# Cosine attention of a language-model tower: queries multiplied from PSUM with the rectifier in the same step, biases added in bf16 parts

## Chip, cores and metric

One Trainium2 chip, one core. The time is device microseconds of one execution of the whole program; the kernel before was timed in three runs. The profile is of one more execution.

## What is computed

A two-layer tower over 8 sequences of 512 tokens with 256 features: token embedding, top-k attention, a mixture of experts, then the stage that the change is about, and a block-sparse feed-forward layer, each on a layer norm of the residual. The stage in question, cut to what matters (`query` is the normed residual, 8 x 512 rows of 256; in the reference's own axes L = 8 and N = 512, so that attention runs over the 8 sequences at each of the 512 positions, 16 heads of 16):

```python
qn = _ln(query, g1, b1)
q = relu(_phm(qn, qA, qS, qb))
k = relu(_phm(query, kA, kS, kb))
v = _phm(query, vA, vS, vb)
q_ = concatenate([q * s, q * c]); k_ = concatenate([k * s, k * c])   # s, c: sine and cosine of the sequence number
kv = einsum('nld,nlm->ndm', k_, v)
z = 1 / maximum(einsum('nld,nd->nl', q_, k_.sum(axis=1)), 1e-6)
attn = einsum('nld,ndm->nlm', q_, kv) * z
out = _ln(attn + qn, g2, b2)
return _phm(out, oA, oS, ob) + out
```

`_phm(x, A, S, b)` is `x @ W + b`, with W put together from Kronecker products of A and S. The biases qb, kb and vb are not zero. The kernel uses q_l . k_j * cos(angle_l - angle_j) as the weight between sequences l and j.

## The kernel before

The program is a row of stages, each a block in which the engines run their own instruction lists and wait for each other by semaphores. Weights W of the stage (`W_phm`) and the bias rows (`phm_bias`, one partition) are made ready in the mixture of experts before it: SyncE loads the parts (`load_phm`, L1173), and POOL (GpSimd) builds W in four portions (`build_phm`, L1187) between its other duties.

*Mixture of experts* (`moe`, L1204). 39 groups of 256 token rows pass through: SyncE loads a group's rows, TensorE transposes them and multiplies them by the group's expert (L1343, L1356), VectorE copies the transposed rows (L1523 to L1525) and scales the result (L1537), and POOL scatters it to `moe_out` (L1406) and fetches the weights of the group four ahead (L1390). POOL's list is in order: for group k the fetch for k + 4, then a wait for the scaled result, then two scatters, and behind groups 5, 11, 17 and 23 one portion of `build_phm`. VectorE's copy for group k (L1521) waits for the scatter of group k - 4, its scaling (L1535) for that of group k - 2.

*Cosine attention* (`cos_attention`, L1568), after two layer norms. The 512 positions are four row blocks (`it`) of 128; a tile n is block it = n // 8 of sequence l = n % 8. Per tile TensorE makes three projections: query, key and value (L1602), each two f32 products over the 256 input features and one product of a row of ones with the f32 bias row (L1606). ScalarE takes query and key out of PSUM with the rectifier, into `cos_q` and `cos_k` (L1641), and the value with a copy (L1650). The key buffer is double, by row block; those of queries and values are single.

VectorE runs `score` (L1674) for each query l of a row block: the product with all eight keys at once (L1677, 128 x 2048), the sum over the 16 features of a head (L1680), the cosines (L1683), the sum over the sequences (L1685), its lower limit and reciprocal (L1687, L1689) and the division (L1691). POOL then multiplies all eight value tiles by these weights, a mix (L1665), TensorE sums the eight by products with the identity (L1629), and VectorE adds the sum to the rows (`collect`, L1698) two queries later, with the moments for the next layer norm (L176) between. The weights `cos_a` and the mixes are double buffers, by the parity of l.

The order is written out by hand. TensorE: the queries and keys of row block 0 (8 tiles), then per row block the eight values, and for each l the query and key of the next row block and the sum of l:

```python
for n in range(BATCH):
    queries_keys(n)
for it in range(SEQ_TILES):
    for n in range(it * BATCH, (it + 1) * BATCH):
        ...
        projection(2, psV[:, n % 2, 0:D], m.xT, n).then_inc(s["v_made"], 1)
    for n in range(it * BATCH, (it + 1) * BATCH):
        if it < SEQ_TILES - 1:
            queries_keys(n + BATCH)
        pe.wait_ge(s["mixed"], START + n + 1)
```

At the end of a row block VectorE collects the last two sums, so it waits for the last mix and the last sum. ScalarE may overwrite the values only when all mixes of the row block are done (L1647), so the next block's first mix waits for TensorE's eight value projections. VectorE enters a row block when all its keys and queries have been kept (L1703). A query's buffer is written again when the query has been scored (L1638).

## Time and profile before

| What | us |
|---|---|
| median of 3 timed runs | 3720.59 (3716.67 to 3755.13) |
| the profiled execution | 3715.57 |
| its span on the core | 3713.6 |
| mixture of experts, loop over groups | about 2430 to 2740 |
| cosine attention, the block of L1593 | 2853 to 3221 |
| VectorE's waits in that block, largest | 32.6 for the first keys, 32.0 in five waits for sums |

Times in the trace count from the span's start. In a timeline row the first number is the start and the second the duration in us; in brackets stands how long the engine was idle before it and what ended that. PE is TensorE's products, PEld its weight loads, DVE VectorE, ACT ScalarE, POOL GpSimd, SP SyncE. An f32 product is two rows (two passes), a bf16 one is one. Where a row of a tile or a source gives three durations they are the least, the median and the most, in ns.

### The profile page before, as it was taken

How to read it: one execution, taken by the hardware profiler on the slowest of the kernel's cores; microseconds unless marked ns; L12 is line 12 of the kernel's file. 1: busy time of each engine (PE TensorE's matmuls, PEld its weight loads, DVE VectorE, ACT ScalarE, POOL GpSimd, SP SyncE). 2: the span in 40 equal slices, each digit the busy share in tenths (PEclk: the TensorE clock that was granted, in tenths of full speed). 3: DMA queues.
4: the chain of work that ended last, by engine and by line, in shares of the span. 5: the costliest groups of instructions: out<-in, count | busy, mean ns of one | idle time of the engine just before them, and what ended most of it. 6: DMA issues, size and time to landing. Idle time of an engine off the chain costs nothing. (4 is left out here: it accounts for less than half of the span.)

```text
span 3713.6 us, 51398 instructions
## 1 busy us (share of the span) xinstructions
PE 2861.4 (77%) x12967; PEld 1664.4 (45%) x13104; DVE 2430.7 (65%) x8229; ACT 1720.0 (46%) x4285; POOL 471.4 (13%) x630
## 2 busy tenths in 40 slices
PE   4277577777777877777777756889996888597999
PEld 2145233333333333333333335678884666355455
DVE  1244599998998999899999955212246788833211
ACT  1121488788778888878888811112222110001111
POOL 3011000000000000000000000636510334200000
PEclk9777588787878788878888876799996998756999
DMA  5722201101101100110110021256630000000000
GB/s 98 149 98 90 77 17 33 31 18 33 32 17 33 32 26 23 33 30 19 32 32 21 7 83 47 101 167 210 221 129 1 1 1 1 0 0 24 12 11 23
DMA packets 130271, 186.68 MB, mean 50 GB/s; under 512 B 22603, under 2 KB 98587, under 8 KB 124844
## 3 DMA queue, kind: packets, MB, share of 16 engines
q1 hardware_dynamic: 116507, 124.87, 12.3%
q0 software_dynamic: 13456, 58.89, 4.8%
q14 instruction: 258, 2.11, 0.2%
q8 instruction: 50, 0.82, 0.1%
HBM read 126.65 MB, written 68.32 MB: 53 GB/s over the span
## 5 line engine op out<-in xcount | busy, mean ns | idle before, releaser
L687 ACT ACTIVATE sgn<-X,nthr 128x512 bf16<-128x512 f32 x1024 | 722.9, 707 | 113.9 <-DVE nthr L886 112.1
L551 PE MATMUL psS_at<-k_ring,q_ring 128*128 (+1 forms) x959 | 431.7, 502 | 228.8 <-DVE Z L1001 115.9
L551 PEld LDWEIGHTS psS_at<-k_ring,q_ring 128*128 (+1 forms) x1024 | 106.9, 109 | 647.8 <-issue 555.2
L694 ACT ACTIVATE PT<-psT_at 128x512 f32<-128x512 f32 x512 | 291.1, 590 | 216.1 <-PE psT_at L603 209.1
L795 DVE TENSOR_SCALAR_CACHE_REDUCE X<-psS_at 128x512 f32<-128x512 f32 x512 | 336.9, 687 | 50.0 <-PE psS_at L551 36.6
L687 ACT ACTIVATE sgn<-X,thr 128x512 bf16<-128x512 f32 x512 | 363.0, 712 | 13.8 <-DVE X L795 12.3
L788 DVE TENSOR_SCALAR_CACHE_REDUCE M<-X,thr 128x512 bf16<-128x512 f32 x512 | 360.1, 742 | 0.0
L579 PE MATMUL psS_at<-M,push 128*128 128x512 bf16 x512 | 234.2, 457 | 138.0 <-DVE Z L960 137.4
L597 PE MATMUL psT_at<-turn,Z 128*128 128x128 bf16 x2048 | 249.9, 258 | 38.7 <-ACT PT L694 18.3
L597 PEld LDWEIGHTS psT_at<-turn,Z 128*128 128x128 bf16 x2048 | 193.7, 118 | 171.7 <-issue 93.6
L600 PE MATMUL psT_at<-maxT,pick 24*128 24x128 bf16 x2048 | 239.9, 248 | 0.0
L615 PE MATMUL psO_at<-PT,v_now 128*32 128x512 f32 x1024 | 237.7, 606 | 0.2
L748 POOL TENSOR_TENSOR low<-floor,top 128x8 f32<-128x8 f32 x64 | 12.9, 202 | 1597.4 <-DVE X L795 1597.4
L603 PE MATMUL psT_at<-q_ring,k_ring 128*128 (+1 forms) x448 | 205.8, 459 | 0.0
L1629 PE MATMUL psSum_cos<-cos_mix,ident 128*128 128x256 f32 x512 | 149.1, 456 | 60.2 <-POOL cos_mix L1665 60.2
L687 ACT ACTIVATION_READ_ACCUMULATOR sgn<-X,nthr 128x1 f32 x1024 | 191.0, 186 | 0.0
L1001 DVE MATCH_REPLACE8 Z<-best,psS_at 128x512 bf16<-128x512 f32 x256 | 174.3, 681 | 0.0
L960 DVE MATCH_REPLACE8 Z<-best,psS_at 128x512 bf16<-128x512 f32 x256 | 171.3, 681 | 0.0
L1665 POOL TENSOR_TENSOR cos_mix<-cos_v,cos_a 128x2048 f32<-128x2048 f32 x32 | 125.4, 3921 | 352.7 <-DVE cos_a L1691 288.6
L1383 ACT ACTIVATE hidden<-psH_moe,ring_w 128x256 f32<-128x256 f32 x156 | 65.5, 471 | 224.4 <-PE psH_moe L1343 224.4
L600 PEld LDWEIGHTS psT_at<-maxT,pick 24*128 24x128 bf16 x2048 | 135.3, 105 | 72.1 <-issue 39.9
L1677 DVE TENSOR_TENSOR cos_prod<-cos_q,cos_k 128x2048 f32<-128x2048 f32 x32 | 135.2, 4224 | 34.8 <-ACT cos_k L1641 32.6
(351 smaller groups left out, 5173.9 us busy)
## 6 DMA issues: line engine op xcount, KB each, us to landing
q_ring<-q_parts SPq DMA_DIRECT2D x256, 64.0 KB, 2.4
k_ring<-k_parts SPq DMA_DIRECT2D x256, 64.0 KB, 2.3
moe_in<-empty_row SPq DMA_DIRECT2D x1, 10062.0 KB
group_rows<-moe_in SPq DMA_DIRECT2D x39, 258.0 KB, 5.2
v_rows<-v_stage SPq DMA_DIRECT2D x8, 1024.0 KB, 4.3
v_now<-v_rows SPq DMA_DIRECT2D x32, 256.0 KB, 3.8
moe_rows<-moe_out SPq DMA_DIRECT2D x8, 1024.0 KB, 8.1
q_parts<-parts SPq DMA_DIRECT2D x16, 384.0 KB, 2.6
```

Source lines behind the costliest of these rows:

```text
L551: return nc.tensor.matmul(psS[:, i, :], flat(ring[0][:, bass.ds(r, 1), i * P:(i + 1) * P]), flat(ring[1][:, bass.ds(r, 1), :]), start=True ...
L579: nc.tensor.matmul(psS[:, i, :], push[:], M[:, ST * u + i, :], start=False, stop=True).then_inc(s["pushed"], 1)
L597: nc.tensor.matmul(out[:, i * P:(i + 1) * P], Z[:, u, i, j * P:(j + 1) * P], turn[:], start=(i == 0), stop=False, skip_group_check=True)
L600: nc.tensor.matmul(out[:, i * P:(i + 1) * P], pick[LO:LO + PARTS, ST * u + i, :], maxT[LO:LO + PARTS, par, :], start=False, stop=False, sk ...
L603: nc.tensor.matmul(out, flat(ring[1][:, bass.ds(r, 1), j * P:(j + 1) * P]), flat(ring[0][:, bass.ds(r, 1), :]), start=False, stop=True, sk ...
L615: mm = nc.tensor.matmul(psO[at:at + 2 * HD, :], v_now[:, 2 * par + u, j, :], PT[:, u, j, :], start=(j == 0), stop=(j == ST - 1), skip_grou ...
L687: nc.scalar.activation(sgn[:, 1 if which else 0, ST * u + i, :], X[:, held, ST * u + i, :], ACT.Sign, bias=bias, accum_out=cnt[:, which, S ...
L694: nc.scalar.activation(PT[:, u, j, :], psT[:, j % 2, :], ACT.Exp).then_inc(s["exped"], 1)
L788: nc.vector.tensor_scalar(M[:, at, :], X[:, held, at, :], thr[:, at:at + 1], float(KEEP), ALU.is_gt, ALU.subtract, accum_out=need[:, at:at ...
L795: nc.vector.tensor_scalar(X[:, held, at, :], psS[:, i, :], 1.0, None, ALU.mult, ALU.max, accum_out=top[:, par, at:at + 1]).then_inc(s["cop ...
L960: nc.vector.match_replace(Z[:, 0, i, :], best[:, i, :], psS[:, i, :], -BIG).then_inc(s["replaced"], 1)
L1001: nc.vector.match_replace(Z[:, 1, i, :], best[:, ST + i, :], psS[:, i, :], -BIG).then_inc(s["replaced"], 1)
```

## The change

- The queries are no longer taken out of PSUM. VectorE's product reads them there, as one fused operation: the larger of query and 0, times the key. `cos_q` is gone, and the PSUM banks of queries and keys are apart (`psQ_cos`, `psK_cos`, two banks each).
- TensorE makes eight keys at the start, then two queries; in the loop the key of the next row block and the query of two steps ahead. A query's projection waits for the product two before it (`multiplied`), and a product for its query (`asked`). ScalarE keeps keys alone; it may write a key buffer when the row block two before has been multiplied.
- The bias of query, key and value is added by a product of three rows in bf16 instead of one row in f32: the f32 bias is split into three bf16 parts whose sum is the bias. POOL makes the parts once, in the mixture of experts behind the scatters of group 24 (`split_phm_bias`). The output projection's bias stays as it was.

The semaphores `multiplied` and `asked` are added to the stage's list; otherwise the diff is:

```diff
@@ -1178,7 +1178,7 @@
             sp.dma_start(A[half * 64:(half + 1) * 64, x, :, :, :],
                          t["A_" + name][half:half + 1].to_broadcast((64, PHM * DC * PHM)).rearrange("p (n c j) -> p n c j", n=PHM, c=DC)).then_inc(s["loaded"], 16)
             sp.dma_start(S[half * 64:(half + 1) * 64, x, :, :], t["S_" + name].rearrange("n k l -> k n l")).then_inc(s["loaded"], 16)
-        sp.dma_start(m.phm_bias[:, x, :], t["bias_" + name]).then_inc(s["loaded"], 16)
+        sp.dma_start(m.phm_bias[:, x, :], t["bias_" + name].to_broadcast((3, D))).then_inc(s["loaded"], 16)
     for x, name in enumerate(("g1", "b1", "g2", "b2")):
         sp.dma_start(m.ln_gains[:, x, :], t[name].to_broadcast((P, D))).then_inc(s["loaded"], 16)
     sp.wait_ge(s["loaded"], START + 16 * (4 * 5 + 4))
@@ -1198,6 +1198,28 @@
     if n:
         for x in range(4):
             nc.gpsimd.tensor_tensor(m.W_phm[:, x, :, :], m.W_phm[:, x, :, :], prod[:, x, :].rearrange("p (c e) -> p c e", c=DC), ALU.add)
+        pool.drain()
+
+
+def split_phm_bias(nc, pool, m, prod, part):
+
+    whole = m.phm_bias[:, 0:3, :].rearrange("p x d -> p (x d)")
+    out = m.bias_parts[:].rearrange("p x d -> p (x d)")
+    left = prod[0:3, 0:2, :].rearrange("p x e -> p (x e)")[:, 0:3 * D]
+    nc.gpsimd.memset(m.ones3[:], 1.0)
+    src = whole
+    for j in range(3):
+        nc.gpsimd.tensor_copy(part[:, j, :], src)
+        pool.drain()
+        if j < 2:
+            nc.gpsimd.tensor_tensor(left, src, part[:, j, :], ALU.subtract)
+            pool.drain()
+            src = left
+    for j in range(3):
+        nc.gpsimd.tensor_scalar(part[:, j, :] if j else out, part[:, j, :], m.ident[0:3, j:j + 1], None, ALU.mult)
+    pool.drain()
+    for j in range(1, 3):
+        nc.gpsimd.tensor_tensor(out, out, part[:, j, :], ALU.add)
         pool.drain()
 
 
@@ -1233,6 +1255,7 @@
         phm_A = sb("phm_A", [P, 4, PHM, DC, PHM])
         phm_S = sb("phm_S", [P, 4, PHM, D // PHM])
         phm_prod = sb("phm_prod", [P, 4, DC * D])
+        bias_part = sb("bias_part", [3, 3, 3 * D], BF16)
         H = sb("hidden", [P, 2, HC, WIDE])
         Xg = sb("group_rows", [P, RING, 2, ROW])
         XT = sb("group_xT", [P, 2, DC, WIDE])
@@ -1408,6 +1431,8 @@
                                             oob_is_err=False).then_inc(returned[k % 2], 16)
                 if k % 6 == 5 and k // 6 < PHM:
                     build_phm(nc, pool, m, phm_A, phm_S, phm_prod, k // 6)
+                if k == 6 * PHM:
+                    split_phm_bias(nc, pool, m, phm_prod, bias_part)
 
         @block.vector
         def _(v):
@@ -1580,14 +1605,15 @@
 
         with ExitStack() as c2:
             sb2 = lambda n, sh, dt=F32: c2.enter_context(nc.sbuf_tensor(n, sh, dt))
-            Q, V = (sb2(n, [P, BATCH, D]) for n in ("cos_q", "cos_v"))
+            V = sb2("cos_v", [P, BATCH, D])
             K = sb2("cos_k", [P, 2, BATCH, D])
             prod = sb2("cos_prod", [P, BATCH, D])
             mix = sb2("cos_mix", [P, 2, BATCH, D])
             cosines = sb2("cosines", [P, BATCH, BATCH])
             a = sb2("cos_a", [P, 2, BATCH * HEADS])
             den = sb2("cos_den", [P, HEADS])
-            psQK = c2.enter_context(nc.psum_tensor("psQK_cos", [P, 4, 512], F32))
+            psQ = c2.enter_context(nc.psum_tensor("psQ_cos", [P, 2, 512], F32))
+            psK = c2.enter_context(nc.psum_tensor("psK_cos", [P, 2, 512], F32))
             psV = c2.enter_context(nc.psum_tensor("psV_cos", [P, 2, 512], F32))
             psSum = c2.enter_context(nc.psum_tensor("psSum_cos", [P, 2, 512], F32))
             block = c2.enter_context(nc.Block())
@@ -1603,16 +1629,22 @@
                     it, l = n // BATCH, n % BATCH
                     for ch in range(DC):
                         nc.tensor.matmul(out, src[:, ch, bass.ds(l * SEQ + it * P, P)], W[:, x, ch, :], start=(ch == 0), stop=False)
-                    return nc.tensor.matmul(out, m.ones[0:1, :], bias[:, x, :], start=False, stop=True)
-
-                def queries_keys(n):
+                    return nc.tensor.matmul(out, m.ones3[:], m.bias_parts[:, x, :], start=False, stop=True)
+
+                def keys(n):
                     if n >= 2:
-                        pe.wait_ge(s["kept"], START + 2 * (n - 1))
-                    projection(0, psQK[:, 2 * (n % 2), 0:D], qnT, n)
-                    projection(1, psQK[:, 2 * (n % 2) + 1, 0:D], m.xT, n).then_inc(s["made"], 1)
+                        pe.wait_ge(s["kept"], START + n - 1)
+                    projection(1, psK[:, n % 2, 0:D], m.xT, n).then_inc(s["made"], 1)
+
+                def queries(n):
+                    if n >= 2:
+                        pe.wait_ge(s["multiplied"], START + n - 1)
+                    projection(0, psQ[:, n % 2, 0:D], qnT, n).then_inc(s["asked"], 1)
 
                 for n in range(BATCH):
-                    queries_keys(n)
+                    keys(n)
+                queries(0)
+                queries(1)
                 for it in range(SEQ_TILES):
                     for n in range(it * BATCH, (it + 1) * BATCH):
                         if n >= 2:
@@ -1620,7 +1652,9 @@
                         projection(2, psV[:, n % 2, 0:D], m.xT, n).then_inc(s["v_made"], 1)
                     for n in range(it * BATCH, (it + 1) * BATCH):
                         if it < SEQ_TILES - 1:
-                            queries_keys(n + BATCH)
+                            keys(n + BATCH)
+                        if n + 2 < TILES:
+                            queries(n + 2)
 
                         pe.wait_ge(s["mixed"], START + n + 1)
                         if n >= 2:
@@ -1632,16 +1666,15 @@
 
             @block.scalar
             def _(act):
-                def keep_queries_keys(n):
+                def keep_keys(n):
                     it, l = n // BATCH, n % BATCH
                     if it:
-                        act.wait_ge(s["scored"], START + n - BATCH + 1)
+                        act.wait_ge(s["multiplied"], START + (it - 1) * BATCH)
                     act.wait_ge(s["made"], START + n + 1)
-                    for x, dst in ((0, Q[:, l, :]), (1, K[:, it % 2, l, :])):
-                        nc.scalar.activation(dst, psQK[:, 2 * (n % 2) + x, 0:D], ACT.Relu).then_inc(s["kept"], 1)
+                    nc.scalar.activation(K[:, it % 2, l, :], psK[:, n % 2, 0:D], ACT.Relu).then_inc(s["kept"], 1)
 
                 for n in range(BATCH):
-                    keep_queries_keys(n)
+                    keep_keys(n)
                 for it in range(SEQ_TILES):
                     if it:
                         act.wait_ge(s["mixed"], START + BATCH * it)
@@ -1650,7 +1683,7 @@
                         nc.scalar.copy(V[:, n % BATCH, :], psV[:, n % 2, 0:D]).then_inc(s["v_kept"], 1)
                     if it < SEQ_TILES - 1:
                         for n in range((it + 1) * BATCH, (it + 2) * BATCH):
-                            keep_queries_keys(n)
+                            keep_keys(n)
 
             @block.gpsimd
             def _(pool):
@@ -1674,7 +1707,9 @@
                 def score(it, k, l):
 
                     al = a[:, l % 2, :]
-                    nc.vector.tensor_tensor(prod[:], Q[:, l:l + 1, :].to_broadcast((P, BATCH, D)), K[:, k, :, :], ALU.mult)
+                    v.wait_ge(s["asked"], START + it * BATCH + (l + 1))
+                    nc.vector.scalar_tensor_tensor(prod[:], psQ[:, l % 2:l % 2 + 1, 0:D].to_broadcast((P, BATCH, D)), 0.0, K[:, k, :, :],
+                                                   ALU.max, ALU.mult).then_inc(s["multiplied"], 1)
                     v.drain()
                     v.wait_ge(s["mixed"], START + it * BATCH + max(l - 1, 0))
                     nc.vector.tensor_reduce(al, prod[:].rearrange("p l (h d) -> p (l h) d", d=HD), AX.X, ALU.add)
@@ -1700,7 +1735,7 @@
                 with v.Fori(0, SEQ_TILES // 2) as pair:
                     for k in range(2):
                         it = pair * 2 + k
-                        v.wait_ge(s["kept"], START + 2 * BATCH * (it + 1))
+                        v.wait_ge(s["kept"], START + BATCH * (it + 1))
                         for l in range(BATCH):
                             score(it, k, l)
                             if l >= 3:
@@ -1726,7 +1761,7 @@
                         pe.wait_ge(s["oadded"], START + i - 3)
                     for ch in range(DC):
                         nc.tensor.matmul(psO[:, i % 4, 0:D], qnT[:, ch, i * P:(i + 1) * P], W[:, 3, ch, :], start=(ch == 0), stop=False)
-                    nc.tensor.matmul(psO[:, i % 4, 0:D], m.ones[0:1, :], bias[:, 3, :], start=False, stop=True).then_inc(s["omade"], 1)
+                    nc.tensor.matmul(psO[:, i % 4, 0:D], m.ones[0:1, :], bias[0:1, 3, :], start=False, stop=True).then_inc(s["omade"], 1)
 
             @block.vector
             def _(v):
@@ -1952,7 +1987,9 @@
             return dump(sems)
         m.xT = sb(c, "xT1", [P, DC, TOKENS])
         m.W_phm = sb(c, "W_phm", [P, 4, DC, D])
-        m.phm_bias = sb(c, "phm_bias", [1, 4, D])
+        m.phm_bias = sb(c, "phm_bias", [3, 4, D])
+        m.bias_parts = sb(c, "phm_bias_parts", [3, 3, D], BF16)
+        m.ones3 = sb(c, "ones3", [3, P], BF16)
         m.ln_gains = sb(c, "ln_gains", [P, 4, D])
         with ExitStack() as c2:
             rows = sb(c2, "moe_rows", [P, TILES, D + 2])
```

In the rows of order below, names are tiles (out<-in), the last figure is the shape of the output, and x2 counts the same instruction in a row. TensorE where the value projections end and the first sum of a row block comes, before:

```order
L1605 MATMUL psV_cos<-W_phm,xT 128x256 x2
L1606 MATMUL psV_cos<-phm_bias,ones 128x256
L1605 MATMUL psQK_cos<-W_phm,qnT 128x256 x2
L1606 MATMUL psQK_cos<-phm_bias,ones 128x256
L1605 MATMUL psQK_cos<-W_phm,xT 128x256 x2
L1606 MATMUL psQK_cos<-phm_bias,ones 128x256
L1629 MATMUL psSum_cos<-cos_mix,ident 128x256 x8
```

and now:

```order
L1631 MATMUL psV_cos<-W_phm,xT 128x256 x2
L1632 MATMUL psV_cos<-phm_bias_parts,ones 128x256
L1631 MATMUL psK_cos<-W_phm,xT 128x256 x2
L1632 MATMUL psK_cos<-phm_bias_parts,ones 128x256
L1631 MATMUL psQ_cos<-W_phm,qnT 128x256 x2
L1632 MATMUL psQ_cos<-phm_bias_parts,ones 128x256
L1663 MATMUL psSum_cos<-cos_mix,ident 128x256 x8
```

The key now stands ahead of the query, the query is that of two steps ahead and no longer of the next row block, and the bias product reads the parts.

POOL in the mixture of experts, from the build behind group 23 on, before:

```order
L1195 TENSOR_TENSOR phm_prod<-phm_S,phm_A 128x512 x4
L1200 TENSOR_TENSOR W_phm<-W_phm,phm_prod 128x512 x4
L1390 DMA ring_w<-w_rows,expert_row 128x2052
L1406 DMA moe_out<-group_out,goes 8192x256 x2
L1390 DMA ring_w<-w_rows,expert_row 128x2052
```

and now:

```order
L1413 DMA ring_w<-w_rows,expert_row 128x2052
L1429 DMA moe_out<-group_out,goes 8192x256 x2
L1209 MEMSET ones 3x128
L1212 CAST bias_part<-phm_bias 3x768
L1215 TENSOR_TENSOR phm_prod<-phm_bias,bias_part 3x768
L1212 CAST bias_part<-phm_prod 3x768
L1215 TENSOR_TENSOR phm_prod<-phm_prod,bias_part 3x768
L1212 CAST bias_part<-phm_prod 3x768
L1219 ISA
L1219 TENSOR_SCALAR phm_bias_parts<-bias_part,ident 3x768
L1219 TENSOR_SCALAR bias_part<-bias_part,ident 3x768 x2
L1222 TENSOR_TENSOR phm_bias_parts<-phm_bias_parts,bias_part 3x768 x2
L1413 DMA ring_w<-w_rows,expert_row 128x2052
```

The new operations stand between the scatters of group 24 and the weight fetch for group 29, two DMAs behind the build, which is where it was.

## Rows read from the trace of the kernel before

**Rows 1.** Tiles cos_prod and cos_a, whole run: duration in ns, least/median/most.

```profile
L1677 DVE TENSOR_TENSOR cos_prod<-cos_q,cos_k x32: 2273/5330/5667, 2881.4 to 3200.1; 128x2048 f32<-128x2048 f32 x32
...
L1680 DVE TENSOR_REDUCE cos_a<-cos_prod x32: 2285/2286/2287, 2883.9 to 3205.6; 128x128 f32<-128x2048 f32 x32
...
L1691 DVE TENSOR_TENSOR cos_a<-cos_a,cos_den x32: 291/292/3508, 2887.6 to 3209.6; 128x128 f32<-128x128 f32 x32
...
L1665 POOL TENSOR_TENSOR cos_mix<-cos_v,cos_a x32: 3672/3678/5663, 2894.9 to 3209.9; 128x2048 f32<-128x2048 f32 x32
```

**Rows 2.** Timeline: start us, duration us, engine; two products and a mix.

```profile
2916.03 3.69 POOL L1665 TENSOR_TENSOR cos_mix<-cos_v,cos_a 128x2048 f32<-128x2048 f32 x1 [6.41 <-DVE cos_a L1691]
...
2916.20 0.41 DVE L1698 TENSOR_TENSOR query<-query,psSum_cos 128x256 f32 x1
...
2916.52 5.34 DVE L1677 TENSOR_TENSOR cos_prod<-cos_q,cos_k 128x2048 f32<-128x2048 f32 x1
...
2926.63 5.33 DVE L1677 TENSOR_TENSOR cos_prod<-cos_q,cos_k 128x2048 f32<-128x2048 f32 x1
```

**Rows 3.** Timeline, the attention block's start.

```profile
2853.70 1.10 PE L1605 MATMUL psQK_cos<-W_phm,qnT 128*128 128x256 f32 x4 [0.93 <-PEq L207]
...
2854.73 0.69 PE L1606 MATMUL psQK_cos<-phm_bias,ones 1*128 1x256 f32 x2
...
2855.35 1.13 PE L1605 MATMUL psQK_cos<-W_phm,xT 128*128 128x256 f32 x4
...
2881.42 2.29 DVE L1677 TENSOR_TENSOR cos_prod<-cos_q,cos_k 128x2048 f32<-128x2048 f32 x1 [32.56 <-ACT cos_k L1641]
...
2887.85 2.28 DVE L1677 TENSOR_TENSOR cos_prod<-cos_q,cos_k 128x2048 f32<-128x2048 f32 x1
...
2906.29 5.47 DVE L1677 TENSOR_TENSOR cos_prod<-cos_q,cos_k 128x2048 f32<-128x2048 f32 x1
```

**Rows 4.** Timeline, PE in the last stage: f32 products with a bf16 one.

```profile
3517.74 1.98 PE L1823 MATMUL psH_ffn<-xT,ffn_w 128*128 x4
...
3519.66 0.38 PE L1826 MATMUL psM_ffn<-maskT,ffn_spread 16*128 x1
...
3519.97 1.98 PE L1823 MATMUL psH_ffn<-xT,ffn_w 128*128 x4
```

**Rows 5.** Timeline, passing from one row block to the next.

```profile
2956.40 3.68 POOL L1665 TENSOR_TENSOR cos_mix<-cos_v,cos_a 128x2048 f32<-128x2048 f32 x1 [6.41 <-DVE cos_a L1691]
...
2960.13 6.32 PE L1629 MATMUL psSum_cos<-cos_mix,ident 128*128 128x256 f32 x16 [3.20 <-POOL cos_mix L1665]
...
2966.61 0.42 DVE L1698 TENSOR_TENSOR query<-query,psSum_cos 128x256 f32 x1 [9.30 <-PE psSum_cos L1629]
...
2980.39 3.68 POOL L1665 TENSOR_TENSOR cos_mix<-cos_v,cos_a 128x2048 f32<-128x2048 f32 x1 [20.32 <-ACT cos_v L1650]
```

**Rows 6.** Source of line 1200 (ns), and timeline in the mixture of experts.

```profile
L1200 POOL TENSOR_TENSOR W_phm<-W_phm,phm_prod x12: 1264/1266/1271, 2541.4 to 2634.7; 128x512 f32<-128x512 f32 x12
...
2639.38 0.99 POOL L1406 DMA_INDIRECT moe_out<-group_out,goes  x1 [0.30 <-issue]
...
2643.43 0.17 DVE L1523 CAST goes<-group_rows 128x2 int32<-128x2 f32 x1 [6.53 <-DMA moe_out<-group_out,goes]
...
2644.39 3.69 PE L1343 MATMUL psH_moe<-group_xT,ring_w 128*128 128x256 f32 x16 [0.62 <-issue]
...
2651.81 3.62 PE L1343 MATMUL psH_moe<-group_xT,ring_w 128*128 128x256 f32 x16
```

**Rows 7.** Timeline, POOL: a chain of small dependent operations.

```profile
480.32 0.19 POOL L754 CAST max_parts<-low 128x8 bf16<-128x8 f32 x1
...
480.66 0.20 POOL L756 TENSOR_TENSOR max_parts<-low,max_parts 128x8 bf16<-128x8 f32 x1
```

**Rows 8.** Sources of lines 904 and 1503: duration in ns, least/median/most.

```profile
L904 DVE SCALAR_TENSOR_TENSOR upd_far<-upd_sq,dist x64: 156/165/170, 434.7 to 2129.1; 128x8 f32<-128x8 f32 x64
...
L1503 DVE SCALAR_TENSOR_TENSOR per_group<-counting,per_expert,per_group x7: 258/259/303, 2327.7 to 2329.8; 128x39 f32<-128x39 f32 x7
```

2 lines of the change are left out of this document (1 added, 1 removed).

## Prediction

> **What bounds the kernel now.** I read the page's busy slices first, then the chain of waits, the waits of the attention block (2853 to 3221 us), and the timelines of that block and of the mixture of experts. The page's chain covers only the last stage, so the block's own limit has to be read from its timeline. There VectorE works nearly without a pause, and the reader should look at one length: the query-key product, 2.27 us at its shortest, has a median of 5.33 [rows 1]. The timeline shows why. POOL's mix of the query before runs from 2916.03 to 2919.72; the product is issued at 2916.52 and ends at 2921.86, which is 2.14 after the mix has ended [rows 2]. So it stands still for the mix and then runs its normal length. The reduction of the same 2048 elements, which reads one SBUF operand, takes 2285 to 2287 ns in all 32 cases, while the small product of two SBUF operands reaches 3508 [rows 1]. An addition with one operand in PSUM and one in SBUF ran at 2916.20, in the middle of a mix, in 0.41 [rows 2]. What is stretched therefore has both inputs in SBUF. A loaded step takes 10.11 us from product to product [rows 2], a free one 6.43 [rows 3]; a loaded step without the stretch would be 10.11 - 3.05 = 7.06.
>
> **The product itself.** Per row block (four of them) queries 3 to 7 meet a mix with their product: 20 products. Reading queries from PSUM, each should take 2.28 plus next to nothing, in place of 5.33: 20 x 3.05 = 61.0. The fused form at this size is in no row. The nearest has 8 elements and takes 165 ns, as long as other operations of that size; the far one has 39 elements and 259 ns [rows 8], which as a slope, 94 ns / 31 elements = 3.0 ns, would give 0.165 + 2040 x 0.0030 = 6.3 us. I take the nearer row and unfused speed, 2.30, and so 0.02 x 32 = 0.6 lost; it could at best lose nothing. A new wait stands ahead of each product (that its queries are in PSUM). Behind it the whole chain to the mix is queued. The product now starts at 2916.52, 0.09 before the addition ahead of it ends (at 2916.61) [rows 2]; if the wait ends that overlap it costs 32 x 0.09 = 2.9. Net 57.5.
>
> **TensorE's projections and the start.** A projection is two f32 products, a bias product and the switch, 1.65 us from 2853.70 to 2855.35 [rows 3] and, at 1.68, 16 of them until the product can start. In the last stage a one-pass bf16 product of 16 rows and 512 columns stands between f32 ones: four f32 passes and it come to 2.23, and from its start to the next 0.31 [rows 4]. At 256 columns half of its streaming (0.22) goes, so 0.20, against 0.62 for the f32 bias [rows 3]: 0.42 off each projection, 1.26 in place of 1.68. It might be nothing (the switch could cost more with three rows) or 0.5. Before, VectorE waits 32.56 us for 16 projections, and its first product starts 27.7 after TensorE's [rows 3]. Now it needs eight keys and one query, 9 x 1.26 = 11.3, plus the same tail of 27.7 - 16 x 1.68 = 0.8: start at 12.1, **15.6 gained**. Its third query needs 20 projections (8 keys, 2 queries, 8 values, 1 key, 1 query), 25.2 + 0.7 = 25.9, or 13.8 after the first product, when two free steps need 12.9. Its fourth needs the first sum to be through and two projections more: mix from 11.5, stretched no more, to 15.2, sum to 19 or 20, then 2.5: about 22. Before, the fourth product started 24.9 after the first (2906.29) [rows 3]: **2.4 gained**. If the bias were no cheaper, these two would be 11 and -2.
>
> **Passing from block to block.** VectorE waits there 9.30 us for the last mix (3.68) and the last sum (6.32) [rows 5]; both stay. The values come after them: the mix starts at 2980.39, 20.3 us after the one before [rows 5], now 8 x 0.42 = 3.4 earlier. Before, this mix met a small product of the second query and stretched it to as much as 3.51 [rows 1]; earlier, it meets the one ahead of it for some 1.2 only, so three times 3.2 - 1.2 = **6 gained** (0 to 10). The last sum took 6.32 after 3.20 us of idle TensorE, where 16 passes at full clock (four passes of twice the length take 1.9) [rows 4] are some 3.6. With steps of 7.1, TensorE has 3.6 + 2 x 1.26 = 6.1 to do per step and idles some 1 us, so the clock should stay at its upper level more often: I take **2** (0 to 8). ScalarE loses 32 evacuations, which nobody waited for after the start: nothing.
>
> Sum for the attention block: 57.5 + 15.6 + 2.4 + 6 + 2 = 83.5 us.
>
> **What the bias parts cost.** They are built by POOL behind the scatter of group 24, right after a build of the weights, and all that POOL issues queues behind them: the weights of group 29 and the scatters of 25. The order shows a memset and ten operations of 768 elements, with eight drains. An operation of 512 takes 1266 ns, one of 8 takes 200 [rows 6, 7]: slope 2.1 ns, so 768 take 1.81, ten 18.1. The drain between small ones is 480.66 - 480.51 = 0.15 [rows 7]: 1.2. Together S = 19 us. Ends: six operations with one input might cost their fixed part only (8.5 us in all), and a drain might cost ten times as much (S = 31).
> How much reaches the path is seen one group earlier. The scatter issued at 2639.38 ends at 2640.37, VectorE's next copy starts at 2643.43 after waiting 6.53 for it to land, and TensorE idles 0.62 [rows 6]. The next group is 7.42 later (2644.39 to 2651.81). So VectorE may be held till 2643.43 + 7.4 = 2650.8 before TensorE idles more. The next scatter now ends S + 3 x 1.3 = S + 3.9 after 2640.37 and lands 3.1 later, at 2647.4 + S. TensorE loses S - 3.4 = **15.5 us** (5 to 28). Its idle time here is only that 0.62, so nothing gives this back.
> The Trainium skill (GPSIMD Engine Reference, § 4.1 Engine selection) says operations with one input run at roughly line rate on GpSimd and two-input ones about half as fast. The rows above show cast and subtraction alike at 8 elements (0.19 and 0.20), where that can't be seen; by the rule the six single-input ones would shrink to an estimated 0.8 each, S to 13 and the loss to 10, and the time would be 6 us less.
>
> The sum: 3715.6 (the profiled execution) - 83.5 + 15.5 = 3647.6. That execution is 1 us below the lowest timed run (3716.67) and 5 below the median; I forecast 3647 as what an undisturbed median gives.
>
> **Rivals.**
> *The stretch stays.* If a second operand from SBUF is enough to be stopped by the mix, 61 is not gained: 3647 + 61 = 3708. For it: no row has a long PSUM-and-SBUF operation under a mix. Against it: the 0.41 at 2916.20, and the reduction. By the Trainium skill (SBUF — State Buffer, § Who interferes with whom) a VectorE instruction with at most one SBUF input doesn't contend with GpSimd, and the trace agrees with its 0.41.
> *The fused product is slow (the other side).* By the slope of rows 8 it takes 6.3, so 4.0 x 32 = 128 more: 3647 + 128 = 3775, slower by 54. It decides from 74/32 = 2.3 us extra on each, a product of 4.6. Against it: the nearer row.
> *TensorE becomes the bound.* If every sum runs at 6.3, as after idle time now [rows 5], and projections with it at the lower clock (2.5 each), a step is some 8.8 to 11, above 7.1; 15 steps with both projections, and little in the last block, would give back 15 x 1.7 = 26 to 15 x 3 = 45: some 3680. Against it: the 6.32 came after 3.20 us without work, while a TensorE that sets the pace has none; and behind only 0.93 of idle time at the block's start its projections ran 1.65 apart [rows 3].
>
> **How the numbers follow.** Forecast 0.83, stretch stays 0.06, slow fused product 0.04, TensorE bound 0.07. The forecast's own bounds are 3630 (S small, sums at full clock) to 3665 (S = 31, no clock gain); for 8 times in 10 I reach over part of the TensorE case: 3630 to 3682. This kernel's timing can tell about 1% from no change, 37 us: faster by more than that holds for the forecast and most of the TensorE case, 0.87; within it 0.08; slower 0.05.
>
> **What would show each step.** In the profile after: products of 2.3 us and no more long ones; the first product about 12 us after TensorE's first projection; projections 1.26 apart; product to product some 7.1; one VectorE wait for a scatter of some 20 us in the mixture of experts, and that stage 15 longer. A median product above 4.6 would turn the sign; products still of 5.3 would leave a gain of 8 us in all; short products with a VectorE that waits ahead of each would mean that TensorE sets the pace.

## The result, and the profile after

The changed kernel takes 3642.15 us in the median of four runs (3608.9 to 3646.55), the kernel before 3721.03 in four (3716.67 to 3755.13); the ratio of the runs is 0.974, 95% interval 0.9684 to 0.9796. The profiled execution took 3646.55, with a span of 3644.4. Repeated on another chip it took 3641.95 (3637.85 to 3645.38, six runs) beside 3713.74: ratio 0.9786, interval 0.974 to 0.9832. The two medians of the first comparison alone would give 0.979. One of the four runs of the changed kernel, 3608.9, lies 33 us under the others, and one of the kernel before, 3755.13, lies 34 above its others; both pull the ratio down. Without the two, the means are 3643.7 and 3719.6, ratio 0.9796. What they probably are comes out of the experiments (TensorE's clock in stages where both kernels run the same products). A median below is of all runs of a kernel; a ratio leaves out runs more than 1.5% above the kernel's fastest, which only e2 has.

Tiles `cos_prod` and `cos_a`, whole run, as in [rows 1]: least, median and most in ns.

```profile
L1711 DVE SCALAR_TENSOR_TENSOR cos_prod<-psQ_cos,cos_k x32: 2273/2284/2292, 2886.7 to 3132.4; 128x2048 f32<-128x2048 f32 x32
L1715 DVE TENSOR_REDUCE cos_a<-cos_prod x32: 2285/2286/2287, 2889.1 to 3134.8; 128x128 f32<-128x2048 f32 x32
```

```profile
L1718 DVE TENSOR_TENSOR cos_a<-cos_a,cosines x32: 291/293/1715, 2891.5 to 3137.2; 128x128 f32<-128x128 f32 x32
...
L1726 DVE TENSOR_TENSOR cos_a<-cos_a,cos_den x32: 291/293/3294, 2892.9 to 3138.9; 128x128 f32<-128x128 f32 x32
L1698 POOL TENSOR_TENSOR cos_mix<-cos_v,cos_a x32: 3677/3684/3690, 2899.0 to 3139.3; 128x2048 f32<-128x2048 f32 x32
```

No product is long any more: 2273 to 2292 ns in all 32 cases, where the median was 5330. The small products of two SBUF operands still reach 3294, since the mixes are as before. The timeline of a loaded step, against [rows 2]:

```profile
2915.93 3.69 POOL L1698 TENSOR_TENSOR cos_mix<-cos_v,cos_a 128x2048 f32<-128x2048 f32 x1 [2.97 <-DVE cos_a L1726]
2916.10 0.41 DVE L1733 TENSOR_TENSOR query<-query,psSum_cos 128x256 f32 x1
2916.43 2.29 DVE L1711 SCALAR_TENSOR_TENSOR cos_prod<-psQ_cos,cos_k 128x2048 f32<-128x2048 f32 x1
...
2923.41 2.28 DVE L1711 SCALAR_TENSOR_TENSOR cos_prod<-psQ_cos,cos_k 128x2048 f32<-128x2048 f32 x1
```

The product is issued 0.50 us behind the mix and runs through it. From product to product it is 6.98 us, in place of 10.11; the addition ahead of the product (2916.10 + 0.41) still overlaps it by 0.08, so the new wait costs nothing. The block's start, against [rows 3]:

```profile
2875.13 1.10 PE L1631 MATMUL psK_cos<-W_phm,xT 128*128 128x256 f32 x4 [0.94 <-PEq L207]
...
2876.17 0.28 PE L1632 MATMUL psK_cos<-phm_bias_parts,ones 3*128 3x256 bf16 x1
...
2876.38 1.13 PE L1631 MATMUL psK_cos<-W_phm,xT 128*128 128x256 f32 x4
...
2886.65 2.29 DVE L1711 SCALAR_TENSOR_TENSOR cos_prod<-psQ_cos,cos_k 128x2048 f32<-128x2048 f32 x1 [15.99 <-PE psQ_cos L1632]
```

```profile
2909.44 2.28 DVE L1711 SCALAR_TENSOR_TENSOR cos_prod<-psQ_cos,cos_k 128x2048 f32<-128x2048 f32 x1
```

A projection is 1.25 to 1.27 us with its bf16 bias product of 0.28, of which 0.21 pass until the next starts. The first product starts 11.5 us after TensorE's first projection (27.7 before) and the fourth 22.8 after the first (24.9 before). VectorE waits for hardly anything inside a row block after that (1.4 us for one sum). Passing to the next block, against [rows 5] (block 2 to 3):

```profile
3008.65 3.68 POOL L1698 TENSOR_TENSOR cos_mix<-cos_v,cos_a 128x2048 f32<-128x2048 f32 x1 [3.66 <-DVE cos_a L1726]
...
3012.38 3.32 PEld L1663 LDWEIGHTS psSum_cos<-cos_mix,ident 128*128 128x128 f32 x16 [1.46 <-POOL cos_mix L1698]
...
3016.26 0.42 DVE L1733 TENSOR_TENSOR query<-query,psSum_cos 128x256 f32 x1 [6.70 <-PE psSum_cos L1663]
```

The last sum takes 3.72 us here, not 6.32, and VectorE waits 6.70 for mix and sum. In the other three passages of the changed kernel it waits 6.56, 6.56 and 6.93; before, the four waits were 9.30, 6.70, 6.70 and 8.83.

What the bias parts cost, against [rows 6]: POOL's list, VectorE's wait and TensorE's idle time in the mixture of experts.

```profile
2644.85 0.81 POOL L1212 CAST bias_part<-phm_bias 3x768 bf16<-3x768 f32 x1
2647.85 1.63 POOL L1215 TENSOR_TENSOR phm_prod<-phm_bias,bias_part 3x768 f32<-3x768 f32 x1 [2.19 <-issue]
...
2653.43 2.20 POOL L1219 TENSOR_SCALAR phm_bias_parts<-bias_part,ident 3x768 bf16<-3x768 bf16 x1 [0.24 <-issue]
...
2660.15 3.38 POOL L1222 TENSOR_TENSOR phm_bias_parts<-phm_bias_parts,bias_part 3x768 bf16<-3x768 bf16 x2
2664.34 1.05 POOL L1413 DMA_INDIRECT ring_w<-w_rows,expert_row  x1 [0.80 <-issue]
```

```profile
2670.43 0.17 DVE L1548 CAST goes<-group_rows 128x2 int32<-128x2 f32 x1 [20.91 <-DMA moe_out<-group_out,goes]
```

```profile
2671.39 4.18 PE L1366 MATMUL psH_moe<-group_xT,ring_w 128*128 128x256 f32 x9 [15.23 <-issue]
```

```profile
2671.00:2674.00 3.00, 2.61 (x6) 2.18 (x7) 1.14 (x3) 0.00 (x0) 2.39 (x3) 0.50 0.87 328
```

POOL is held from 2644.70 (the memset) to 2664.34, its next fetch: 19.6 us. VectorE's copy waits 20.91 for the scatter behind it, and TensorE idles 15.23. Behind that idle time TensorE is at clock 0.50 from 2671 to 2674 (the last line: busy time of PE, PEld, VectorE, ScalarE and POOL, then the granted clock), and this group's 16 products take 5.8 us where 3.6 is usual, so that the groups' stretch grows by 17.9 and not by 15.2. The order of the weights and scatters is then caught up, but the time is not given back.

The stages of every profiled execution, worked out from the first and last starts that the tiles' views show (us). "Groups" is from TensorE's first product of a routed group to its last, "block" from the first projection of the attention block to the last sum's addition, "output" from there to the router products of the last stage, that is two layer norms with the output projection between them.

| Kernel | groups | block | output |
|---|---|---|---|
| before | 285.8 | 366.0 | 162.2 |
| changed | 303.7 | 273.5 | 163.7 |
| changed, again | 303.6 | 273.4 | 163.2 |
| e1 f32 bias | 285.8 | 293.2 | 162.2 |
| e2 before with bias parts | 303.9 | 356.0 | 115.7 |
| e3 parts late | 285.9 | 273.6 | 163.1 |
| e4 fused, from SBUF | 286.2 | 402.2 | 162.5 |
| e5 plain, from PSUM | 304.1 | 276.7 | 115.9 |
| e6 changed, filled | 302.9 | 273.6 | 114.6 |
| e7 before, filled | 285.9 | 365.6 | 114.8 |
| e8 late, filled | 285.7 | 273.3 | 114.9 |
| e9 parts spread | 302.8 | 273.5 | 163.3 |
| e10 half a mix | 285.8 | 304.3 | 162.5 |
| e11 late, output bias in parts | 285.8 | 273.5 | 103.6 |
| e12 the same, filled | 287.0 | 276.6 | 102.0 |
| e13 before, no output bias | 285.8 | 365.2 | 98.7 |
| e14 parts behind every second group | 291.1 | 275.3 | 162.6 |

So the block is 92.5 us shorter, and from the router of the mixture of experts (2275.1 before, 2279.4 now) to the attention's first projection it is 17.1 longer. Up to that router the two profiled executions already differ by 4.3 us, in stages that the change doesn't touch; such an offset differs between executions and chips (the attention of the stage before starts at 415 to 434 us in the profiles of this study), so runs below are compared with the kernel before on their own chip, whose median was 3713.7, 3722.3, 3726.8, 3725.6 and 3720.7 in the five sets.

### The profile page after: what moved, and what is told of

Read it like the earlier page. It is cut to its first block and busy times, and to the rows that moved or that the text cites. A ratio compares the mean times of both kernels' runs of the same rounds, so it can differ in the third digit from the quotient of the medians.

```text
span 3644.4 us, 51195 instructions
## 1 busy us (share of the span) xinstructions
PE 2802.9 (77%) x12871; PEld 1633.7 (45%) x13008; DVE 2363.0 (65%) x8229; ACT 1711.0 (47%) x4253; POOL 480.1 (13%) x641
## 5 line engine op out<-in xcount | busy, mean ns | idle before, releaser
L579 PE MATMUL psS_at<-M,push 128*128 128x512 bf16 x512 | 226.7, 443 | 143.1 <-DVE Z L960 143.0
L1366 PE MATMUL psH_moe<-group_xT,ring_w 128*128 128x256 f32 x624 | 143.7, 384 | 18.2 <-issue 18.2
L1698 POOL TENSOR_TENSOR cos_mix<-cos_v,cos_a 128x2048 f32<-128x2048 f32 x32 | 117.9, 3684 | 267.9 <-ACT cos_v L1683 170.7
L1663 PE MATMUL psSum_cos<-cos_mix,ident 128*128 128x256 f32 x512 | 130.3, 412 | 27.5 <-POOL cos_mix L1698 27.5
```

The lines of the kernel that those rows point to most:

```text
L579: nc.tensor.matmul(psS[:, i, :], push[:], M[:, ST * u + i, :], start=False, stop=True).then_inc(s["pushed"], 1)
```

## Experiments

**The changed kernel again** (unchanged, `r0_after_again`).

> The changed kernel itself, timed again because its first runs spread from 3608.9 to 3646.6 us. My theory: the profile's parts add up to 69 us less than before (attention block 92.5 shorter, mixture of experts 17 longer, the rest a few us of noise between stages), so a ratio of 0.980 to 0.982, about 3646 where before has 3720. If the first ratio of 0.974 is what the change gives, some 27 us more are gained in executions that no profile has shown, and the ratio stays near 0.974.

Measured: 3641.95, 71.8 under the kernel before, ratio 0.9786. Six runs within 8 us of each other; groups and block as in the first profile.

**e1: the product from PSUM alone, bias in f32.**

```diff
-return nc.tensor.matmul(out, m.ones3[:], m.bias_parts[:, x, :], start=False, stop=True)
+return nc.tensor.matmul(out, m.ones[0:1, :], bias[0:1, x, :], start=False, stop=True)
...
-                if k == 6 * PHM:
-                    split_phm_bias(nc, pool, m, phm_prod, bias_part)
```

> The changed kernel with the f32 bias product of before and without the bias parts on POOL. Theory (the gain is the end of the stretch, the parts pay for themselves only): products 2.28 us, steps 7.0, first product 15.9 us after TensorE's first projection (nine at 1.68), fourth product 1 to 4 us later after the first than before; attention block 75 to 80 us shorter than before; no loss in the mixture of experts; total 3640 to 3648, the same as the changed kernel within 5 us. Rival (the cheaper bias is a main part of the gain): the attention block gains less than 60, total above 3660.

Measured: 3640.23 (3636.05 to 3642.82), ratio 0.978, the same as the changed kernel within the interval. The groups take 285.8 again, 17.9 less, and the block 293.2, 19.7 more. VectorE's waits in the block of this kernel (us in total, times, longest):

```profile
DVE query L1731 <- PE psSum_cos L1661: 34.0, 8, 6.4
DVE cos_prod L1709 <- PE psQ_cos L1630: 27.0, 6, 19.9
```

Six products wait for their query now: one at the start, 19.9, and five more with 7.1 us together. The changed kernel has the start's alone, 16.0. TensorE is the later one around the row blocks' starts when each projection takes 1.68. So the bias parts as placed are worth 19.7 in the block and cost 17.9 before it: they pay for themselves and no more, and the whole gain of the change is that of the queries in PSUM. This kernel keeps the new order of the projections too: of the 72.8 us that its block is shorter than before, 12.4 come from the first product's earlier start, for which nine projections are needed and no longer 16. No run has the order alone.

**e2: the bias parts alone, in the kernel before** (queries still kept in SBUF).

> The kernel before with the bias parts alone (queries still kept in SBUF by ScalarE). Theory: products still 5.33 at the median; projections 1.27; the first product 6.7 us earlier (16 x 0.42), the third some 3 more, 1 to 3 at each of three block passings, so the attention block 14 to 18 us shorter; the mixture of experts 17 longer; total 3718 to 3726, no change. Rival (TensorE's work sets the step): steps shorter than 10.0 and a total below 3700.

Measured: 3700.72, ratio 0.9931 (0.9885 to 0.9977), a miss for both. The twelve runs fall apart: six are 3672.73 to 3682.08, six are 3719.36 to 3735.58. The profiled one is of the first kind (span 3675.7). Its products are as the theory had them (5.33 at the median) and its groups nearly so (303.9, 18.1 more than before, for 17); its block is 10.0 us shorter (356.0), where the theory had 14 to 18, a miss. But what brings the time down is "output", 46.5 us shorter than before. The engines in 20 us of the output projection, first of the kernel before, then of this one: busy time of each engine, then TensorE's granted clock.

```profile
core 0: us, PE busy (x) PEld busy (x) DVE busy (x) ACT busy (x) POOL busy (x), PEclk, DMA share, GB/s
...
3260.00:3280.00 20.00, 20.00 (x40) 10.47 (x39) 6.17 (x17) 0.00 (x0) 0.00 (x0) 0.50 0.00 1
```

```profile
3268.00:3288.00 20.00, 20.00 (x72) 11.61 (x72) 12.11 (x34) 0.00 (x0) 0.00 (x0) 1.00 0.00 0
```

TensorE is busy for all 20 us in both, at clock 0.50 in the one and 1.00 in the other, 40 products against 72. The output projection is the same code with the same f32 bias in both kernels. With 46.5 added, this execution would be 3677.8 + 46.5 = 3724.3 and inside the 3718 to 3726 expected. The split of the times in two was then the thing to explain (e6, e7, e11 to e13).

**e3: the parts built behind the last scatter.**

```diff
-                if k == 6 * PHM:
-                    split_phm_bias(nc, pool, m, phm_prod, bias_part)
+            split_phm_bias(nc, pool, m, phm_prod, bias_part)
```

> The changed kernel with the bias parts built behind POOL's last scatter in place of behind group 24. Theory (the 15.2 us that TensorE idles at group 29 are POOL's queue): that idle time goes to about 0 and nothing takes its place, because POOL has 140 us without work before the first mix: 15 to 17 us below the changed kernel, 3626 to 3632 by its own profile. Rival (the loss is only moved: VectorE's additions with two SBUF inputs at the end of the stage are stopped by POOL's operations): less than 8 us gained.

Measured: 3620.54 (3615.19 to 3630.03), ratio 0.9733, 21.4 under the changed kernel on the same chip. The groups are back at 285.9, the block stays at 273.6. The theory's size was 15 to 17; the trace gives 17.8.

**e4: the fused product on queries in SBUF; e5: a plain product on queries in PSUM.** Together with the two kernels these are the four combinations of form and place.

```diff
-nc.vector.tensor_tensor(prod[:], Q[:, l:l + 1, :].to_broadcast((P, BATCH, D)), K[:, k, :, :], ALU.mult)
+nc.vector.scalar_tensor_tensor(prod[:], Q[:, l:l + 1, :].to_broadcast((P, BATCH, D)), 0.0, K[:, k, :, :], ALU.max, ALU.mult)
```

> The kernel before with the fused product (the larger of query and 0, times key) on queries in SBUF. Theory (the place of the query decides, two SBUF operands are stopped by POOL's mix): products under a mix stay at 5.33 us, those without at 2.28, block of cosine attention as before, 366 us from TensorE's first projection to the last sum added. Rival (the fused form decides): products of 2.28 us throughout and a block about 62 us shorter.

```diff
-nc.vector.scalar_tensor_tensor(prod[:], psQ[:, l % 2:l % 2 + 1, 0:D].to_broadcast((P, BATCH, D)), 0.0, K[:, k, :, :],
-                                               ALU.max, ALU.mult).then_inc(s["multiplied"], 1)
+nc.vector.tensor_tensor(prod[:], psQ[:, l % 2:l % 2 + 1, 0:D].to_broadcast((P, BATCH, D)), K[:, k, :, :], ALU.mult).then_inc(s["multiplied"], 1)
```

> The changed kernel with a plain product of query and key, the query in PSUM; it leaves the rectifier of the queries out. Theory (the place decides): products 2.27 to 2.29 us throughout, block 273 us as in the changed kernel. Rival (the fused form decides): products of 5.33 under a mix, block about 335 us.

The products of e4, then of e5 (least, median, most in ns):

```profile
L1677 DVE SCALAR_TENSOR_TENSOR cos_prod<-cos_q,cos_k x32: 2272/5328/5664, 2910.5 to 3241.8; 128x2048 f32<-128x2048 f32 x32
```

```profile
L1711 DVE TENSOR_TENSOR cos_prod<-psQ_cos,cos_k x32: 2272/2284/2292, 2892.9 to 3139.9; 128x2048 f32<-128x2048 f32 x32
```

The place decides; the form has no part. But both whole times were off: e4 took 3757.55 and its block 402.2, 36 above the 366 expected, and e5 3604.28. For e5 it is the output projection again (115.9). For e4 it is the block's start. TensorE there in the kernel before, in e4 and in e5:

```profile
2853.00:2882.00 29.00, 28.30 (x101) 16.48 (x102) 0.58 (x1) 5.66 (x17) 0.00 (x0) 1.00 0.01 2
```

```profile
2859.00:2911.00 52.00, 51.71 (x99) 27.87 (x100) 0.49 (x1) 5.26 (x16) 0.00 (x0) 0.50 0.00 1
2911.00:2936.00 25.00, 25.00 (x49) 13.16 (x49) 13.54 (x15) 2.98 (x8) 0.32 (x1) 0.50 0.00 0
```

```profile
2882.00:2884.00 2.00, 2.00 (x6) 1.23 (x5) 0.00 (x0) 0.39 (x1) 0.00 (x0) 0.50 0.00 0
...
2886.00:2888.00 2.00, 2.00 (x9) 1.15 (x8) 0.00 (x0) 0.56 (x2) 0.00 (x0) 1.00 0.00 0
```

In e4, whose bias is f32, TensorE works without a pause at 0.50 from 2859 to 2936, and VectorE's first product comes after 51.2 us, not 27.7. In e5, with bias parts, TensorE starts at 0.50 too and is at 1.00 some 7 us later: VectorE's first product comes after 15.2, not 11.5. So starting at the low level costs 36 us of the block in the one form (402.2 against 366.0) and 3.2 in the other (276.7 against 273.5). These two kernels differ in the order of their projections as well; e11 and e13 change the bias product alone.

**e6 and e7: TensorE kept at work ahead of the output projection**, in the changed kernel and in the one before. The extra products' result is read by nobody.

```diff
+            def filler(count):
+                for _ in range(count if fill is not None else 0):
+                    nc.tensor.matmul(fill[:, 0:D], m.ident[:], m.W_phm[:, 3, 0, :], start=True, stop=True)
+
+            filler(8)
             for s in range(STEPS):
...
                 tr.then_inc(turned, 1)
+                filler(1)
```

> The changed kernel, with TensorE given extra products whose result nobody reads in the layer norm ahead of the output projection: eight before its first transposes, one behind each of its 16 steps. Theory (the two groups of times, such as 3673 to 3682 and 3719 to 3736 of the kernel with the bias parts alone, come from the granted clock of the output projection, which what TensorE does before it tips): clock 1.0 from the output projection's start, it and the norm 116 us in place of 163, median 3642 - 47 = 3595. Rival (the clock there isn't set by TensorE's work ahead of it): clock stays 0.5 there, 3640 to 3645, or a mix of both times.

> The kernel before with the same extra products in the layer norm ahead of the output projection. Theory: clock 1.0 in the output projection, 3714 - 47 = 3667, and the difference to the changed kernel with the same extras is that of the two kernels without, 72 to 75 us. Rival (the clock there isn't set by TensorE's work ahead of it): 3710 to 3716.

Measured: e6 3602.22 (3599.72 to 3608.07), ratio 0.9663; e7 3676.33 (3675.56 to 3677.79), ratio 0.986. That is 120.1 and 46.0 under the kernel before of that set (3722.3): against 71.8 without the extras, 48.3 for the changed kernel. Both "output" stages are some 48 us shorter, no run of the eight is of the other kind, and between e6 and e7 lie 74.1 us, the same as between the kernels without the extras (71.8 to 78.9). The clock ahead of the projection and in it, in e6:

```profile
3188.00:3194.00 6.00, 4.25 (x28) 3.18 (x26) 1.72 (x2) 2.93 (x5) 0.00 (x0) 1.00 0.01 3
3194.00:3248.00 54.00, 53.91 (x192) 30.98 (x192) 33.67 (x93) 0.00 (x0) 0.00 (x0) 1.00 0.00 0
```

So what TensorE does ahead of the projection tips the level, and the gain of the change is the same with the level held up. That doesn't show that the change leaves the odds of the level alone: without extras, a time that fits the upper level comes in 6 of 12 runs of e2, in 1 of 10 of the changed kernel, and in none of 49 of the kernel before. Why is open.

**e8: e3 with the same extras.**

> The changed kernel with the bias parts built behind the last scatter, and with the extra TensorE products in the layer norm ahead of the output projection. Theory (the two gains are of different stages and add): 3620.5 (parts late) - 40 (what the extra products gave the changed kernel) = 3580, of which 3575 to 3586 would be one. Rival (part of it is given back): 3590 to 3602, as the changed kernel with extra products alone.

Measured: 3583.01 (3581.87 to 3585.07), ratio 0.9603. The gains add.

**e9: the parts in eight portions**, one behind each of groups 24 to 31.

```diff
-                if k == 6 * PHM:
-                    split_phm_bias(nc, pool, m, phm_prod, bias_part)
+                if 24 <= k < 32:
+                    split_phm_bias(nc, pool, m, phm_prod, bias_part, k - 24)
```

> The changed kernel, with the bias parts built in eight portions of 0.9 to 2.6 us, one behind each of groups 24 to 31. Theory (POOL's list may be late by some 3.4 us per group before TensorE waits): no portion is above that, so nothing is lost, 3618 to 3625, TensorE's wait of 15 us in the mixture of experts is gone. Rival (whatever POOL does there is lost by its length): 3640 to 3645, as in the changed kernel.

Measured: 3649.62 (3643.12 to 3651.59) beside 3726.82, ratio 0.9777, and the groups take 302.8: nothing gained. The first portion in POOL's list (a cast, then a subtraction), and a later one that is a single scaling of 2.20 us:

```profile
2649.99 0.99 POOL L1430 DMA_INDIRECT moe_out<-group_out,goes  x1 [0.30 <-issue]
...
2651.09 0.81 POOL L1213 CAST bias_part<-phm_bias 3x768 bf16<-3x768 f32 x1
2654.11 1.63 POOL L1216 TENSOR_TENSOR phm_prod<-phm_bias,bias_part 3x768 f32<-3x768 f32 x1 [2.20 <-issue]
```

```profile
2675.82 0.99 POOL L1430 DMA_INDIRECT moe_out<-group_out,goes  x1 [0.31 <-issue]
...
2676.92 2.20 POOL L1220 TENSOR_SCALAR phm_bias_parts<-bias_part,ident 3x768 bf16<-3x768 bf16 x1
...
2681.76 0.17 DVE L1549 CAST goes<-group_rows 128x2 int32<-128x2 f32 x1 [7.55 <-DMA moe_out<-group_out,goes]
...
2682.65 1.05 POOL L1414 DMA_INDIRECT ring_w<-w_rows,expert_row  x1 [3.53 <-issue]
```

The portions are short but POOL stands behind them. Between the cast's end (2651.90) and the subtraction are 2.20 us, and the subtraction starts 3.13 after the scatter ended, which is about when a scatter has landed [rows 6]. Behind the scaling POOL issues its next fetch at 2682.65, 5.84 after its scatter ended, 0.89 after VectorE saw that scatter land. So a portion took 4.0 to 6.8 us of POOL's list, and POOL, which was behind from the build of the weights, never caught up: with the fetch and two scatters (3.9 us) that is more than the 7.4 of a group. Here and in the changed kernel the drain of a portion ends within 1 us of the landing of the scatter ahead of it. But e3 shows that this isn't the whole of it:

```profile
2730.14 0.81 POOL L1212 CAST bias_part<-phm_bias 3x768 bf16<-3x768 f32 x1
2734.45 1.64 POOL L1215 TENSOR_TENSOR phm_prod<-phm_bias,bias_part 3x768 f32<-3x768 f32 x1 [3.50 <-issue]
```

There the scatter ahead was issued at 2729.01 and lands 2.1 us after that, at 2731.1, and yet the subtraction starts only at 2734.45, 3.50 behind the cast. Nor does a scatter clearly land later for having POOL's work behind it: in e9, from issue to landing, the second scatter of a group takes 3.4 to 6.9 us with a portion behind it and 3.6 to 7.2 in the groups ahead, which have no portion. What these drains wait for stays open.

**e14: the same portions behind every second group** (24, 26 to 38), to tell a slack per group from none. The edit is against e9.

```diff
-                if 24 <= k < 32:
-                    split_phm_bias(nc, pool, m, phm_prod, bias_part, k - 24)
+                if k >= 24 and k % 2 == 0:
+                    split_phm_bias(nc, pool, m, phm_prod, bias_part, (k - 24) // 2)
```

> The changed kernel, with the same eight portions of the bias parts as in the kernel with spread parts, but behind every second group (24, 26 to 38). In that kernel's trace POOL's list stood 4.0 to 6.8 us longer behind a scatter that had a portion, not 0.9 to 2.6, since a drain there ends only about when the scatter has landed. Theory (POOL has 3.6 us to spare in every group and gets behind only when a portion takes more): two groups give 7.2, no portion takes that much, nothing or 1 to 3 us is lost, groups 286 to 289 us, 0.972 to 0.975 of the kernel before. Rival (scatter, copy and product are a closed loop, and what POOL adds is lost each time): groups 300 to 303 us, 0.977 to 0.979.

Measured: 3632.67 (3630.83 to 3636.41) beside 3720.72, ratio 0.9756, 88.1 under the kernel before, against 71.8 for the changed kernel and 93.2 for e3. The ratio can't tell the theory from the rival, the groups can: they take 291.1, so 5.3 us are lost and not 17, though more than the 1 to 3 forecast. TensorE's idle time in that stretch:

```profile
PE psH_moe L1367 <- issue: 4.5, 4, 2.5
```

TensorE idles 4.5 us there in four waits, where it idles 0.6 in e3. The slack is there in every group, and a loop in which POOL's work is lost each time is refuted; a portion of up to 6.8 us uses nearly all of two groups' slack. Why 5.3 us are lost all the same was not taken apart.

**e10: half a mix**, in the kernel before: POOL and TensorE take four of the eight values.

```diff
-                                                V[:].rearrange("p l (h d) -> p (l h) d", d=HD),
+                                                V[:, 0:BATCH // 2, :].rearrange("p l (h d) -> p (l h) d", d=HD),
```

> The kernel before, with POOL's mix and TensorE's sum over four of the eight values only; it leaves half of the attention's sum out. Theory (a product of two SBUF operands stands still till the mix under it has ended): mix 1.85 us, product 2.28 + 1.85 - 0.49 (its start behind the mix's) + 0.03 = 3.6 to 3.7 in place of 5.33. Rival (both slow each other down over their length, at a fixed rate): product over 4.2 or still 5.3, or a mix above 2.2.

```profile
2928.78 1.93 POOL L1665 TENSOR_TENSOR cos_mix<-cos_v,cos_a 128x1024 f32<-128x1024 f32 x1 [6.41 <-DVE cos_a L1691]
...
2929.28 3.58 DVE L1677 TENSOR_TENSOR cos_prod<-cos_q,cos_k 128x2048 f32<-128x2048 f32 x1
```

The kernel took 3663.74 in one run. The product's median is 3.58 us. It ends 2.15 after the mix has ended (2932.86 against 2930.71), as it ended 2.14 after the longer one [rows 2]. It stands still for the mix and then runs nearly its whole length.

**e11: the output projection's bias in bf16 parts too**, on e3; **e12: that with the extras; e13: the kernel before with no bias product in the output projection.** In e11 and e12 the split covers all four biases; its other lines change accordingly.

```diff
-                    nc.tensor.matmul(psO[:, i % 4, 0:D], m.ones[0:1, :], bias[0:1, 3, :], start=False, stop=True).then_inc(s["omade"], 1)
+                    nc.tensor.matmul(psO[:, i % 4, 0:D], m.ones3[:], m.bias_parts[:, 3, :], start=False, stop=True).then_inc(s["omade"], 1)
```

> The changed kernel with the parts late, and the bias of the output projection in bf16 parts too. Theory (where f32 bias products of one row stand between the projections, TensorE at its lower clock stays there for as long as that goes on, with bf16 parts it rises within some 7 us): granted clock 1.0 for most of the output projection, 1.3 us a tile, 3620.5 - 47 - 13 + 4 = 3565 (3558 to 3572). Rival (the form of the bias has no part in the clock): clock 0.5 there in most runs, 2.5 a tile in place of 3.15, 3620.5 - 21 = 3600.

Measured: 3580.23 (3570.26 to 3581.27) beside 3726.82, ratio 0.9589 (0.954 to 0.9637). That is 15 us above the absolute figure of the theory and outside its 3558 to 3572; 13 of them are what the kernel before was slower on this chip than when e3 ran (3713.74). Against the kernel before it is 146.6 less, e3 93.2 less: 53.4 for the output bias, where the theory had 56 and the rival 21. The projection's start, first of e3, then of e11:

```profile
3153.00:3160.00 7.00, 3.82 (x16) 3.00 (x16) 2.82 (x2) 1.93 (x4) 0.00 (x0) 0.50 0.00 0
...
3178.00:3263.00 85.00, 83.67 (x160) 43.99 (x158) 29.28 (x81) 0.00 (x0) 0.00 (x0) 0.50 0.00 0
```

```profile
3175.00:3182.00 7.00, 3.82 (x16) 3.00 (x16) 2.42 (x2) 2.33 (x4) 0.00 (x0) 0.50 0.00 0
3182.00:3186.00 4.00, 3.68 (x9) 2.43 (x9) 1.18 (x3) 0.02 (x1) 0.00 (x0) 0.51 0.01 4
3186.00:3190.00 4.00, 4.00 (x17) 2.31 (x15) 2.94 (x9) 0.00 (x0) 0.00 (x0) 1.00 0.00 0
...
3200.00:3225.00 25.00, 24.71 (x98) 14.68 (x96) 21.23 (x60) 0.00 (x0) 0.00 (x0) 1.00 0.00 1
```

Both come from the layer norm at 0.50. With the f32 bias of one row TensorE is still at 0.50 after 100 us; with the bf16 parts it is at 1.00 from 3186 on.

> The changed kernel with parts late, the bias of the output projection in bf16 parts and the extra TensorE products ahead of it. Theory (both edits act on the same low clock, the second only spares the first 4 us of it): 2 to 5 us less than the kernel without the extra products, 0.958 of the kernel before, 3566 to 3579. Rival (the two are of different causes and add): 40 us less, 0.948.

> The kernel before with no bias product in the output projection; it leaves that bias out. Theory (the f32 products of one row between the projections keep TensorE at its lower clock there): clock 1.0 within 10 us of the projection's start, norm and projection some 100 us in place of 162. Rival (the bf16 product is what lets the clock rise): clock 0.5 to the end of the projection, 2.0 us a tile, about 125 us.

Measured: e12 3574.15 (3567.93 to 3576.89) beside 3725.63, ratio 0.9571 (0.9507 to 0.9635), 151.5 less than before, 5 more than e11 gives and not 40. Extras and bf16 bias cure the same thing. e13 took 3659.90 in one run, with 98.7 for "output":

```profile
3267.00:3271.00 4.00, 4.00 (x13) 3.23 (x13) 1.75 (x5) 0.00 (x0) 0.00 (x0) 0.62 0.02 4
3271.00:3275.00 4.00, 4.00 (x20) 3.54 (x19) 3.86 (x12) 0.00 (x0) 0.00 (x0) 1.00 0.00 0
```

Without any bias product the clock rises too. It is not that the bf16 product lifts the clock, but that the one-row f32 products, where they stand between projections, go with a clock that stays down. What it is about them that does so was not taken apart.

## Why the prediction was right or wrong

The sum was 3715.6 - 83.5 + 15.5 = 3647.6. The profiles give -92.5 and +17.1, which would be 3640.2, and the medians are 3642.15 and 3641.95. Sign and mechanism held, and both medians are inside 3630 to 3682. But the first comparison's ratio, 0.974 of 3721.03, is 3624, with an interval of 3603 to 3645, and so under my low end.

The step that failed is the one behind the sum: that the profiled execution, or "an undisturbed median", gives the rest of the program, with nothing put down for stages that the change doesn't touch. The runs show two lengths there: "output" takes 162.2 to 163.7 us at clock 0.50 and 115.7 to 115.9 at 1.00 (before and changed against e2 and e5), and e4's block took 36 us more with a start at 0.50. Two runs that fit these lengths, 3608.9 and 3755.13, make the ratio 0.974; without them it is 0.9796, and 3647 of 3721 is 0.980. Beside that, terms of the attention block were sized too small by 9.0 us, 5.7 of them in the product. That the profiled execution took 3646.55, 1 us from the sum, is luck: it was 4.3 us later than before up to the router of the mixture of experts and 1.5 longer in "output", which with the 1.6 more that the bias parts cost makes up for most of the 9.

- **The product itself: mis-sized.** Forecast 57.5. Measured, from the fourth product of each row block to its last reduction, 15.65, 15.82, 15.85 and 15.83 us: 63.2. The two deductions were not there: the fused form at 2.284 costs nothing over the plain one (e5 has the same 2284), and the wait ahead of it costs nothing. The first stretched product of a row block was 5.47 to 5.67, not 5.33, and a loaded step went from some 10.1 to 6.99, a little more than the 3.05 of the product.
- **The start: held.** 16.2 against 15.6, with the first product after 11.5 (forecast 12.1). **The fourth product: held,** 2.1 against 2.4. With the f32 bias (e1) they come out at 12.4 and -1.6, where I had 11 and -2.
- **Passing from block to block: mis-sized.** Forecast 6 at three passages. From each later block's first product to its fourth 2.80, 2.88 and 2.80 were gained: 8.5. The mechanism is the one forecast: the first mix starts earlier and meets a small product for 1.4 us more in two of the three blocks and none in the third. Before, it stretched that of the second query by 3.2 in two blocks and by 1.95 in one, not by 3.2 in all three, and the second mix added 0.89 to one of the third query each time, which the forecast didn't count. **The clock of the last sum:** forecast 2, measured 2.6 net from the last reductions to what follows them: 2.6 behind the first row block, -0.3, 0 and 0.3 behind the others. The five, 63.2 + 16.2 + 2.1 + 8.5 + 2.6, make up the 92.5.
- **What the bias parts cost: nearly held, in part by luck.** POOL was held 19.6 us (19 forecast), VectorE waited 20.9, TensorE 15.2 (15.5 forecast), and the stretch from router to attention grew 17.1. The pieces differ from mine, though: the three casts took 0.81, subtractions and additions 1.63 to 1.69, scalings 2.20, where I had 1.81 for each, and the first drain 2.2, where I had 0.15: the ten operations took 15.7 and not 18.1, the rest 3.9 and not 1.2. By the Trainium skill (GPSIMD Engine Reference, § 4.1 Engine selection) one-input operations run at roughly line rate on GpSimd and two-input ones about half as fast; the casts agree with the 0.8 estimated from it, the scalings at 2.20, which have one tensor input and a factor per partition, don't. That only what exceeds POOL's slack is lost held too: TensorE idled 4.4 us less than POOL was held, where I had 3.4. But the groups grew 17.9, since TensorE came back at the lower clock, which the forecast left out. And e14 lost little where e9, whose portions exceed the slack group by group, lost 17.
- **The stretch stays: false.** A PSUM operand with one from SBUF is not stopped: 2.28 under 20 mixes, with either form (e5), and 5.33 with both in SBUF (e4). By the Trainium skill (SBUF — State Buffer, § Who interferes with whom) a VectorE instruction with one SBUF input doesn't contend with GpSimd; the 20 products under a mix agree, at 2.28.
- **The fused product is slow: false**, 2.284. The slope from 8 and 39 elements was a fixed cost and not a rate.
- **TensorE becomes the bound: false** in the loaded steps, at 6.98. (Its upper price was summed too low: a step of 11 against 7.1 would give back 15 x 3.9 = 58, not 45.) Part of its condition did occur, elsewhere: the lower clock persists at the block's start when the bias is f32 (e4), and with bf16 parts it lasts 7 us (e5).
- **The rest of the program as fixed: false.** The output projection's products take 100 us at one level and 54 at the other. In the changed kernel nine of ten timed runs look like the lower level and one, 3608.9, like the upper; that this run was of that kind is inferred from its distance to the others, since it has no profile. The kernel before has in 8 of its 49 timed runs 3743 to 3768, 30 to 42 us above the medians of their sets, which is the size of e4's slow start; that is also inferred.

Undone one by one, then: the queries in PSUM, with the new order of the projections, are worth 73.5 us (e1 beside before), the bias parts as placed nothing, the bias parts placed behind the last scatter 21.

## What to carry to other kernels

Where VectorE's long operation with two SBUF inputs meets POOL's work, price it by POOL's length and not by its own: moving one input to PSUM took the whole stretch away, and neither the fused form nor the extra semaphore cost anything. A cheap preparation in a queue that other engines wait for costs what exceeds the queue's slack, with every drain counted in: nearly all of it in one piece or in eight pieces in a row, a third of that behind every second group, nothing behind the last scatter. Before trusting a median, look whether a stage that the change doesn't touch has two lengths in the runs: here one of 47 us lay beside a gain of 72.

## What the runs showed of the hardware

- TensorE at work without a pause is not always at its upper clock. With f32 bias products of one row between f32 projections it stayed at 0.50 (1.2 GHz of 2.4) for at least 77 us (e4) and for the whole output projection of 100 us (before, changed, e3). The same code ran at 1.00 throughout with TensorE kept at work ahead of it (e6 to e8), and in some executions without that (e2, e5).
- With the bias in three bf16 rows, or with none, the clock rose after 4 to 7 us (e5, e11, e13). Splitting the bias of the output projection was worth 53 us, of which only some 13 are the shorter product itself (e12 against e8, both at the upper level: "output" 102.0 against 114.9).
- A drain of POOL between two operations of 768 elements, the first of them right behind a scatter, took 2.2 us (2651.90 to 2654.11 in e9, 2645.66 to 2647.85 in the changed kernel) and 3.50 in e3; the drains after it in the same lists took 0.16 to 0.24. In e9 and the changed kernel that is about when the scatter had landed, in e3 it is 3.3 us later.
- Behind 15.23 us without work TensorE was at 0.50 for some 3 us: 16 products in 5.8 us, 3.6 otherwise (changed kernel).
- The best kernel of the study, parts late, output bias in parts and extras (e12), is 0.9571 of the kernel before (0.9507 to 0.9635), 0.022 below the changed one (0.9786).
